# A four-layer graph network on one core: node product table in seven steps through three places in PSUM, transposes copied in two parts, final update bank by bank

## The chip, the cores and the metric

The kernel runs on 1 core of one Trainium2 chip. The metric is the device time of one execution in microseconds. A core has a matrix engine (TensorE, PE in the profile, with PEld for its weight loads), a vector engine (VectorE, DVE), an activation engine (ScalarE, ACT), a general one (GpSimd, POOL) and a sequencer that issues transfers (SyncE, SP). Each runs its own program in order. They wait for one another on semaphores. Matrix products are written to PSUM, which this kernel uses as eight banks of 512 float32 columns over 128 partitions. The other tiles lie in SBUF.

## The reference

3125 nodes with 16 features and 103125 edges go through four graph layers, each followed by `x = layernorm(x + layer(x))`. The edges are sorted by target. The change touches the last layer alone:

```python
row, col = src, dst
x_j = x[col]
m = silu(einsum('ei,ej,ijh->eh', x_j, edge_attr_8, W_msg_tp) / sqrt(16 * 8))
m = m @ W_msg_lin / 4
agg = segment_sum(m, row, 3125)
u = silu(einsum('ni,nh,ihk->nk', x, agg, W_upd_tp) / 16)
u = u @ W_upd_lin / 4
x = layernorm(x + (x + u))
```

The three layers before it are a mean of the edge features by target, a relational convolution in two parts with 8 relations, and a hyperbolic convolution with 230 relations. They take the first 2300 us of the span.

## The kernel before

The kernel is one straight program with loops over 62 groups of 13 tiles of 128 edges. The order on every engine is the order in which it is written. Nothing is planned or rescheduled. The stages of the last layer follow each other as below. Line numbers are those of the kernel before.

**Node table.** The message needs, for each edge, the product of its target's features with the weights W_msg_tp. The kernel forms this product once for each node. PE transposes the node features `xc` in 25 blocks of 128 nodes (L1907). The result is 16 partitions x 3200 columns, in banks 0 to 6 of `acc`. DVE copies all of it to SBUF (`nodeT`, L1534). PE then multiplies 49 windows of 128 nodes, which start 64 nodes apart, by `wz_sb` (16 x 128), each window into 128 columns of PSUM (L1915). An fp32 matmul stands in the trace as two instructions, so 49 windows are 98. The 6272 columns don't fit into seven banks, so there are two rounds, of 28 and of 21 windows (ZROUND = 28), both from bank 0 on.

Each value of this table z is kept as three bf16 parts, so that later matmuls can run in bf16. Four operations of a round make them: ACT casts PSUM to the high part (L802), DVE subtracts it from PSUM, which gives `z_rest` in float32 (L1538), ACT casts that to the middle part (L804), and DVE subtracts again for the low part (L1541). PE's second round waits for the first L1538, since that is the last reader of PSUM.

```python
for r, (u0, u1) in enumerate(((0, ZROUND), (ZROUND, ZWIN))):
    act.wait_ge(s_zps, r + 1)
    nc.scalar.copy(z_part[0][...], acc[:, 0:(u1 - u0) * P]).then_inc(s_zhigh, 1)
    act.wait_ge(s_zrest, r + 1)
    nc.scalar.copy(z_part[1][...], z_rest[...]).then_inc(s_zmid, 1)
```

**Edge loop.** All engines wait until both rounds are done (`s_zlow`). Then for each of the 62 groups PE picks table rows by one-hot matmuls (L1935), DVE multiplies by the edge attributes and sums (L1584, L1594), ACT applies silu and makes one-hot matrices (L813 to L834), POOL splits the message in three parts (L718 to L723), DVE spreads them (L1563), and PE adds them up by source node in PSUM (L1672). The change leaves this loop alone. SP issues the loads of the edge loop and of the node features by block (`x_b`) while the node table is made.

**Final update.** The sums of 3200 nodes are laid out as four blocks of 100 partitions, each partition with 8 nodes. For each block PE makes `y_ps` (100 x 2048, four banks, four fp32 matmuls of 512 columns, L1990), DVE multiplies it by the block's sums (L1622) and adds over 16 neighbours in the column order (L1626). Between two blocks stands a full handshake: DVE finishes its sum, sets a tick (L1621), and only then does PE start the next block. After the four blocks follow silu on ACT, two small products on PE, the residual, the layer norm on DVE and the store.

`link(...)` is a helper that makes DVE wait for its own instruction before it goes on. `to_tensor(...)` raises `s_topose` for PE and waits for `s_posed`, and `operand_ready()` is PE's wait for `s_topose`.

Of the kernel before, what the change touches and what calls it, by code (L numbers as in the profile page):

```python
# [47 lines left out]
D = 16  # L48
# [4 lines left out]
BANK = 512  # L53
# [58 lines left out]
LO8 = 8  # L112
BLK8 = P * NW // LO8
HALF8 = BLK8 // 2
ZWIN = 49
ZROUND = 28
WIN64 = 64
PB = 100
NBT = BLK8 // PB
LD = LO8 * D  # L120


def build(nc, x, dst, src, src_flat, dst_flat, first_flat, tile_first, tile_first0, attr16, attr8, rel230, rel8, m1, root1, b1, m2,
# [15 lines left out]
    with ctx:  # L139
        def sb(name, shape, dt=F32):  # L140
            return ctx.enter_context(nc.sbuf_tensor(name, shape, dt))

        def sem(name):
            return ctx.enter_context(nc.semaphore(name))
# [42 lines left out]
        tick = sb("tick", [P, 1])  # L187
# [6 lines left out]
        wz_sb = sb("wz_sb", [D, P])  # L194
# [10 lines left out]
        upd_sb = node_work[:, 0:LO8 * D * D]  # L205
# [2 lines left out]
        w_node = sb("w_node", [P, NW])  # L208
        node_space = sb("node_space", [P, NW, P])
        nodeT = node_space[0:D, :, :]  # L210
        x_b = sb("x_b", [PB, NBT, LD])
        s_wide = {n: sb("n_" + n, [P, NBT * LO8]) for n in ("a", "b", "c", "d", "e", "f", "g", "h")}

# [3 lines left out]
        acc = psum[:, 0:7 * BANK]  # L217
# [23 lines left out]
        z_part = [weights_big[:, 0:ZWIN * P // 2].bitcast(BF16)]  # L241
# [3 lines left out]
        z_rest = big[:, late:late + ZWIN * P]  # L245
# [19 lines left out]
        sums_s, x_bT, u_bT = finals[0], finals[4], finals[5]  # L265
        agg_b, v_b, u_b, y_prod, out_b = [finals[i][0:PB, :] for i in (1, 2, 3, 6, 7)]
# [7 lines left out]
        for ph in ("l1a", "l1b"):  # L274
            n = ON_CHIP[ph]
# [19 lines left out]
        n = ON_CHIP[ph]  # L295
# [71 lines left out]
        s_topose = sem("node_operand_for_tensor")  # L367
        s_posed = sem("node_product_ready")
# [47 lines left out]
        s_pre = sem("message_sum_ready")  # L416
        s_silu = sem("message_silu_ready")
        s_hot8 = sem("src_low_one_hot_ready")
        s_spread = sem("spread_message_ready")
        s_rest = sem("message_rest_ready")  # L420
        s_mid = sem("message_mid_ready")
# [310 lines left out]
        def _(act):  # L732
# [67 lines left out]
            for r, (u0, u1) in enumerate(((0, ZROUND), (ZROUND, ZWIN))):  # L800
                act.wait_ge(s_zps, r + 1)
                nc.scalar.copy(z_part[0][:, u0 * P:u1 * P], acc[:, 0:(u1 - u0) * P]).then_inc(s_zhigh, 1)  # L802
                act.wait_ge(s_zrest, r + 1)
                nc.scalar.copy(z_part[1][:, u0 * P:u1 * P], z_rest[:, u0 * P:u1 * P]).then_inc(s_zmid, 1)  # L804
            act.wait_ge(s_zlow, 2)

            def silu(q, h):
                n = (SUB[h][1] - SUB[h][0]) * D
# [45 lines left out]
        def _(dve):  # L854
            V = nc.vector
# [489 lines left out]
            def to_tensor(ins):  # L1345

                give(ins)
                taken()
# [119 lines left out]
            for q, row in enumerate(STACK):  # L1468
                last = V.tensor_copy(tan_stack[:, :, row:row + K1], tan_part[:, q % 3, :, :])
# [26 lines left out]
            def rest_of_network(near_path):  # L1496
# [39 lines left out]
                for r, (u0, u1) in enumerate(((0, ZROUND), (ZROUND, ZWIN))):  # L1536
                    dve.wait_ge(s_zhigh, r + 1)
                    V.tensor_tensor(z_rest[:, u0 * P:u1 * P], acc[:, 0:(u1 - u0) * P], z_part[0][:, u0 * P:u1 * P],  # L1538
                                    ALU.subtract).then_inc(s_zrest, 1)
# [3 lines left out]
                dve.wait_ge(s_zlow, 2)  # L1543

                def window_hots(q, g, h, s, i):
                    k0, k1 = SUB[h]
# [70 lines left out]
                to_tensor(V.tensor_copy(sums_s, acc_src))  # L1617
                link(V.tensor_scalar(agg_b, acc[0:PB, BANK:BANK + NBT * LD], lin, None, ALU.mult))
                link(V.tensor_copy(x_bT, acc[:, 2 * BANK:2 * BANK + NBT * PB]))
                for bt in range(NBT):  # L1620
                    to_tensor(V.memset(tick[:, :], 0.0))  # L1621
                    link(V.tensor_tensor(y_prod.rearrange("p (l k h) -> p l k h", l=LO8, k=D),  # L1622
                                         y_ps.rearrange("p (l k h) -> p l k h", l=LO8, k=D),
                                         agg_b[:, bt * LD:(bt + 1) * LD].rearrange("p (l h) -> p l h", l=LO8)[:, :, None, :
                                                                        ].to_broadcast([PB, LO8, D, D]), ALU.mult))
                    link(V.reduce_sum(v_b[:, bt * LD:(bt + 1) * LD], y_prod.rearrange("p (c h) -> p c h", h=D), AX_X))  # L1626
# [30 lines left out]
        def _(pe):  # L1657
            M = nc.tensor
# [152 lines left out]
            def operand_ready():  # L1811
                turn[0] += 1
                pe.wait_ge(s_topose, turn[0])
# [85 lines left out]
            def rest_of_network(near_path):  # L1899
# [8 lines left out]
                last.then_inc(s_posed, 1)  # L1908
                operand_ready()
                nodes = nodeT[0:D, :, :].rearrange("p w e -> p (w e)")  # L1910
                for r, (u0, u1) in enumerate(((0, ZROUND), (ZROUND, ZWIN))):
                    if r:
                        pe.wait_ge(s_zrest, r)
                    for u in range(u0, u1):
                        last = M.matmul(acc[:, (u - u0) * P:(u - u0 + 1) * P], nodes[:, u * WIN64:u * WIN64 + P], wz_sb[:, :],  # L1915
                                        start=True, stop=True)
                    last.then_inc(s_zps, 1)
                pe.wait_ge(s_zlow, 2)
                clear(1)

                def first_windows(g):
# [65 lines left out]
                for bt in range(NBT):  # L1987
                    operand_ready()
                    for c in range(4):
                        last = M.matmul(y_ps[:, c * BANK:(c + 1) * BANK], x_bT[:, bt * PB:(bt + 1) * PB],  # L1990
                                        upd_sb[:, c * BANK:(c + 1) * BANK], start=True, stop=True)
                    last.then_inc(s_posed, 1)
# [94 lines left out]
```

## Time and profile before

| What | Value |
|---|---|
| Median of 3 runs | 2996.43 us (2995.28 to 2996.64) |
| The profiled execution, its own time | 2994.64 us |
| Its span in the trace | 2992.8 us |
| PE busy | 2566.3 us (86%) |
| DVE busy | 2266.1 us (76%) |
| ACT busy | 1820.1 us (61%) |
| POOL busy | 1545.0 us (52%) |
| Mean granted clock of TensorE | 0.937 of full |

The busy times are averages over stages with different limits. They say little about one stage. Three views tell more. The chain of waits follows the last instruction back to what released it, step by step. The table of stretches gives for any piece of the span what each engine did and which clock TensorE was granted (1.00 is its upper level of 2.4 GHz, 0.50 its lower of 1.2 GHz, a number between them a mix in time). The timeline gives single instructions in order of start. The node table stands at 2307 to 2354 us of the span, the edge loop at 2354 to 2937, the final update at 2937 to 2990.

### The profile page before, as it was taken

The numbers are of one execution on the slowest core, as the hardware profiler recorded it, in microseconds if no ns is written. First come the engines' busy times: TensorE is split into PE (matmuls) and PEld (weight loads), VectorE is DVE, ScalarE is ACT, GpSimd is POOL, SyncE is SP. The second block draws the span as 40 slices with busy tenths as digits, with TensorE's granted clock in tenths as the row PEclk, the third lists the DMA queues.
The fourth block names the chain that finished last, engine by engine and source line by source line (L and its number), as shares of the span: only waits on it lengthen the run. The fifth ranks groups of instructions, "written<-read, shape, count | busy, mean of one in ns | idle before, by whom it ended". The sixth has DMA issues, their size and how long they took to land.

```text
span 2992.8 us, 79206 instructions
## 1 busy us (share of the span) xinstructions
PE 2566.3 (86%) x26124; PEld 2178.0 (73%) x26125; DVE 2266.1 (76%) x5453; ACT 1820.1 (61%) x3904; POOL 1545.0 (52%) x1710
## 2 busy tenths in 40 slices
PE   0759999996999999995768889898886699999995
PEld 0649999993788888885338888898885566666662
DVE  8876666664777777773558888888885699999995
ACT  0027777761455555540337777777773699999990
POOL 0017777771667777770026666666661144444440
PEclk9979999997999999997989999999997799999998
DMA  4013211111222211110871111111112122222220
GB/s 161 0 28 82 48 37 37 37 31 45 49 45 47 47 33 33 30 25 10 349 300 37 33 36 33 36 33 36 32 32 74 68 95 92 93 95 91 91 74 4
DMA packets 126910, 191.45 MB, mean 64 GB/s; under 512 B 44660, under 2 KB 103500, under 8 KB 123128
## 3 DMA queue, kind: packets, MB, share of 16 engines
q1 hardware_dynamic: 85176, 176.32, 18.2%
q0 software_dynamic: 41664, 14.30, 4.9%
q8 instruction: 31, 0.51, 0.1%
q14 instruction: 39, 0.32, 0.0%
HBM read 141.04 MB, written 49.47 MB: 64 GB/s over the span
## 4 chain that ended last, share of the span: by engine, by line
DVE 32%; PE 26%; issue 17%; POOL 9%; DMA 8%; ACT 5%; DVEq 3%; ACTq 0%; SPq 0%; POOLq 0%
PE acc L1692 14%; POOL rows L687 9%; DVE edge_keys L1563 7%; PE acc L1672 7%; DMA rows<-x_table,gather_row 4%; DVE big L1584 4%; DVE rows L1125 3%; DMA t_table<-big 3%; DVE big L1602 2%; ACT L784 2%; DVE big L1137 2%; DVE moving L1177 1%; PE acc L1874 1%; PE acc L1850 1%; DVE big L1046 1%
## 5 line engine op out<-in xcount | busy, mean ns | idle before, releaser
L1692 PE MATMUL acc<-big 128*128 128x144 bf16 (+1 forms) x10044 | 908.9, 254 | 133.4 <-DVE big L1050 95.5
L1692 PEld LDWEIGHTS acc<-big 128*128 128x128 bf16 x10044 | 796.1, 103 | 226.2 <-issue 98.9
L749 ACT ACTIVATE node_work<-count,edge_keys 128x128 bf16<-128x128 f32 x2418 | 725.6, 387 | 35.4 <-PE acc L1672 15.6
L687 POOL DMA_INDIRECT rows<-t_table,gather_row x496 | 477.1, 962 | 257.3 <-issue 130.0
L1672 PE MATMUL acc<-select,hot_lane 128*128 128x32 f32 (+2 forms) x4836 | 573.0, 277 | 22.5 <-DVE select L1255 21.9
L1672 PEld LDWEIGHTS acc<-select,hot_lane 128*128 128x128 f32 x4836 | 562.3, 194 | 29.3 <-issue 27.5
L687 POOL DMA_INDIRECT rows<-h_table,src_node x434 | 448.4, 1033 | 214.0 <-issue 120.6
L755 ACT ACTIVATE hot_lane<-node_work 128x1664 f32<-128x1664 bf16 x186 | 296.0, 1591 | 420.7 <-PE acc L1672 418.5
L687 POOL DMA_INDIRECT rows<-x_table,gather_row x372 | 358.4, 964 | 270.8 <-DMA x_table<-xc 157.8
L1672 PE MATMUL acc<-big,edge_keys 128*128 128x400 bf16 x2418 | 430.6, 333 | 21.7 <-DVE edge_keys L1563 21.6
L1090 DVE TENSOR_TENSOR big<-acc,hot_window 128x432 f32<-128x432 f32 (+2 forms) x496 | 295.4, 604 | 186.5 <-PE acc L1692 159.4
L1672 PEld LDWEIGHTS acc<-big,edge_keys 128*128 128x128 bf16 x2418 | 230.1, 98 | 187.5 <-issue 33.1
L718 POOL TENSOR_TENSOR edge_keys<-msg,edge_keys 128x112 f32<-128x112 f32 x124 | 145.9, 1176 | 393.0 <-ACT edge_keys L813 393.0
L1706 PE MATMUL acc<-big 128*128 128x136 bf16 x3720 | 253.3, 234 | 0.0
L1706 PEld LDWEIGHTS acc<-big 128*128 128x128 bf16 x3720 | 248.6, 105 | 0.0
L826 ACT ACTIVATE node_space<-count_c,src_blk 128x400 bf16<-128x400 bf16 x434 | 231.8, 614 | 3.0 <-DVE moving L1541 3.0
L1110 DVE TENSOR_REDUCE rows<-big 128x48 f32<-128x432 f32 (+1 forms) x372 | 219.2, 617 | 0.0
L1563 DVE TENSOR_TENSOR edge_keys<-edge_keys 128x896 bf16<-128x896 bf16 x372 | 213.4, 627 | 0.0
L1046 DVE TENSOR_SCALAR big<-big,part_c 128x896 bf16<-128x896 bf16 (+2 forms) x558 | 207.8, 410 | 6.2 <-DMA big<-rel_rows 6.1
L1008 DVE TENSOR_TENSOR hot_small<-count,edge_keys 128x26 f32<-128x26 f32 x248 | 45.8, 185 | 174.8 <-DMA rows<-x_table,gather_row 147.0
L834 ACT ACTIVATE big<-node_space 128x2800 bf16<-128x2800 bf16 x62 | 157.0, 2533 | 0.0
L1137 DVE TENSOR_TENSOR big<-acc,h_row 128x408 f32<-128x408 f32 x248 | 121.2, 509 | 39.3 <-DVE select L1255 26.2
(339 smaller groups left out, 3112.7 us busy)
## 6 DMA issues: line engine op xcount, KB each, us to landing
t_table<-big SPq DMA_DIRECT2D x25, 1840.0 KB, 6.5
hot_lane<-near_rows SPq DMA_DIRECT2D x62, 416.0 KB, 3.5
hot_lane<-window_rows SPq DMA_DIRECT2D x62, 416.0 KB, 3.5
big<-lane_rows SPq DMA_DIRECT2D x62, 224.0 KB
big<-lane_rows SPq DMA_DIRECT2D x62, 192.0 KB, 3.2
big<-lane_rows SPq DMA_DIRECT2D x62, 160.0 KB
big<-rel_rows SPq DMA_DIRECT2D x62, 160.0 KB
rows<-t_table,gather_row POOLq DMA_INDIRECT x496
```

The costliest lines, as they stand in the source:

```text
L687: nc.gpsimd.indirect_dma_start(out=rows[:, s, k, 0:dim], out_offset=None, in_=table, in_offset=bass.IndirectOffsetOnAxis(ap=row[:, t:t + 1 ...
L749: last = nc.scalar.activation(lane_far[:, k * P:(k + 1) * P], count[:, 0:P], ACT.Abs, scale=-1.0, bias=dst_key[:, bass.ds(g * G + k, 1)])
L755: nc.scalar.activation(hot_lane[:, s, :, :].rearrange("p k e -> p (k e)"), lane_far, ACT.Relu, bias=1.0, scale=-1.0).then_inc(s_lanehot[ph ...
L826: last = nc.scalar.activation(away[:, k * BLK8:(k + 1) * BLK8], count_c[:, :], ACT.Abs, scale=-1.0, bias=src_blk8[:, bass.ds(g * G + k, 1)])
L1046: return V.tensor_scalar(hot_T[ph][s][c], lane_row[ph][s], part_c[:, c:c + 1], None, ALU.is_equal)
L1090: V.tensor_tensor(picked(ph, s, j), gathered(ph, s, j).rearrange("p t (d w) -> p t d w", w=WPC), hot_window[:, s, k0:k1, :][:, :, None, :] ...
L1110: V.reduce_sum(to, picked(ph, s, j), AX_X).then_inc(s_row[ph], 1)
L1137: V.tensor_tensor(times_w(m, k1 - k0), selected(m).rearrange("p t (o i) -> p t o i", i=F), h_row[:, s, k0:k1, :][:, :, None, :].to_broadca ...
L1563: last = V.tensor_tensor(spread[h][i][:, 0:n * P].rearrange(by, l=LO8, d=D), hot_low[h][:, 0:n * P].rearrange(by, l=LO8, d=D), part_l3[h][ ...
L1672: return M.matmul(to, lanes, mv, start=False, stop=False, skip_group_check=True)
L1692: last = M.matmul(to[:, k - k0, :], hot_T[ph][s][c][:, k * P:(k + 1) * P], x_part[ph][i][:, c * XW[ph]:(c + 1) * XW[ph]], start=(c == 0 an ...
L1706: last = M.matmul(to[:, k - k0, :], hot_R[s][c][:, k * P:(k + 1) * P], w_sel[i][:, at0:at0 + WX], start=(c == 0 and i == 0), stop=(c == RC ...
```

## The change

The node table is made in seven steps of 8 windows, the last of 1. Step r writes to the slot r mod 3 of two banks each. PE may be three steps ahead of the subtraction that reads PSUM last. ACT and DVE interleave: the high part of step r, then the middle part of step r - 1, and on DVE the rest of step r, then the low part of step r - 1. The transposed features are copied in two parts: DVE takes the first 12 blocks (1536 columns, three banks) as soon as these are transposed, ACT the other 13. PE's first step waits for DVE's part, its second for ACT's.

In the final update the four blocks become sixteen pieces q, one bank each. PE may write bank q once DVE's product of piece q - 4 has been read. DVE does product q, then sum q - 1, in 512 columns each, with waits on semaphores in place of `link`. The waits that end the stage are the same as before.

```diff
-ZROUND = 28
+ZSTEP = 8
+ZSTEPS = [(u, min(u + ZSTEP, ZWIN)) for u in range(0, ZWIN, ZSTEP)]
+ZSLOTS = 3
+ZOUT = len(ZSTEPS)
+NW_A = 12
+        def z_ps(r, n):
+            return acc[:, (r % ZSLOTS) * 2 * BANK:(r % ZSLOTS) * 2 * BANK + n * P]
...
 # ACT
+            act.wait_ge(s_posed_t, 1)
+            nc.scalar.copy(nodeT_flat[:, NW_A * P:], acc[0:D, NW_A * P:NW * P]).then_inc(s_nodeT_a, 1)
+            def z_mid(r):
+                u0, u1 = ZSTEPS[r]
                 act.wait_ge(s_zrest, r + 1)
                 nc.scalar.copy(z_part[1][:, u0 * P:u1 * P], z_rest[:, u0 * P:u1 * P]).then_inc(s_zmid, 1)
+            for r, (u0, u1) in enumerate(ZSTEPS):
+                act.wait_ge(s_zps, r + 1)
+                nc.scalar.copy(z_part[0][:, u0 * P:u1 * P], z_ps(r, u1 - u0)).then_inc(s_zhigh, 1)
+                if r:
+                    z_mid(r - 1)
+            z_mid(ZOUT - 1)
...
 # DVE
-                V.tensor_copy(nodeT[0:D, :, :].rearrange("p w e -> p (w e)"), acc[0:D, 0:NW * P]).then_inc(s_topose, 1)
+                V.tensor_copy(nodeT_flat[:, 0:NW_A * P], acc[0:D, 0:NW_A * P]).then_inc(s_nodeT, 1)
+                for r, (u0, u1) in enumerate(ZSTEPS):
+                    dve.wait_ge(s_zhigh, r + 1)
+                    V.tensor_tensor(z_rest[:, u0 * P:u1 * P], z_ps(r, u1 - u0), z_part[0][:, u0 * P:u1 * P],
+                                    ALU.subtract).then_inc(s_zrest, 1)
+                    if r:
+                        z_low(r - 1)
+                z_low(ZOUT - 1)
...
-                for bt in range(NBT):
-                    to_tensor(V.memset(tick[:, :], 0.0))
-                    link(V.tensor_tensor(y_prod..., y_ps..., agg_b[:, bt * LD:(bt + 1) * LD]..., ALU.mult))
-                    link(V.reduce_sum(v_b[:, bt * LD:(bt + 1) * LD], y_prod..., AX_X))
+                V.memset(tick[:, :], 0.0).then_inc(s_topose, 1)
+                for q in range(4 * NBT):
+                    bt, c = q // 4, q % 4
+                    dve.wait_ge(s_yps, q + 1)
+                    if q >= 4:
+                        dve.wait_ge(s_vb, q - 3)
+                    V.tensor_tensor(y_prod[:, c * BANK:(c + 1) * BANK]..., ALU.mult).then_inc(s_yprod, 1)
+                    if q:
+                        v_sum(q - 1)
+                v_sum(4 * NBT - 1)
...
 # PE
+                    if w == NW_A - 1:
+                        last.then_inc(s_posed, 1)
+                last.then_inc(s_posed_t, 1)
+                pe.wait_ge(s_nodeT, 1)
+                for r, (u0, u1) in enumerate(ZSTEPS):
+                    if r == 1:
+                        pe.wait_ge(s_nodeT_a, 1)
+                    if r >= ZSLOTS:
+                        pe.wait_ge(s_zrest, r - ZSLOTS + 1)
...
+                operand_ready()
+                for q in range(4 * NBT):
+                    bt, c = q // 4, q % 4
+                    if q >= 4:
+                        pe.wait_ge(s_yprod, q - 3)
+                    M.matmul(y_ps[:, c * BANK:(c + 1) * BANK], x_bT[:, bt * PB:(bt + 1) * PB],
+                             upd_sb[:, c * BANK:(c + 1) * BANK], start=True, stop=True).then_inc(s_yps, 1)
```

The order of instructions on PE from the transposes to the start of the edge loop, before. `xc` holds the node features, `node_space` the transposed ones, and `z_rest_ready` is raised by DVE's first subtraction:

```order
L1907 MATMUL acc<-ident,xc 16x128 [waits node_operand_for_tensor]
L1907 MATMUL acc<-ident,xc 16x128 x24
L1915 MATMUL acc<-wz_sb,node_space 128x128 [waits node_operand_for_tensor]
L1915 MATMUL acc<-wz_sb,node_space 128x128 x27
L1915 MATMUL acc<-wz_sb,node_space 128x128 [waits z_rest_ready]
L1915 MATMUL acc<-wz_sb,node_space 128x128 x20
L1669 MATMUL acc<-zeros 128x512 [waits z_low_ready]
```

The same place now (the pair of rows that ends it comes twice more, and a single window after that):

```order
L1948 MATMUL acc<-ident,xc 16x128 [waits node_operand_for_tensor]
L1948 MATMUL acc<-ident,xc 16x128 x24
L1959 MATMUL acc<-wz_sb,node_space 128x128 [waits early_node_features_transposed]
L1959 MATMUL acc<-wz_sb,node_space 128x128 x7
L1959 MATMUL acc<-wz_sb,node_space 128x128 [waits late_node_features_transposed]
L1959 MATMUL acc<-wz_sb,node_space 128x128 x15
L1959 MATMUL acc<-wz_sb,node_space 128x128 [waits z_rest_ready]
L1959 MATMUL acc<-wz_sb,node_space 128x128 x7
```

PE's 49 windows stood in two runs with one wait for DVE between them. Now 24 windows come before the first such wait, and each later wait asks for a subtraction three steps back.

DVE in the final update, before. `node_product_ready` is raised by PE after four banks, and `vector_step` is DVE's wait for its own instruction before:

```order
L1619 COPY big<-acc 128x400 [waits vector_step]
L1621 MEMSET tick 128x1 [waits vector_step]
L1622 TENSOR_TENSOR big<-acc,big 100x2048 [waits node_product_ready]
L1626 TENSOR_REDUCE big<-big 100x128 [waits vector_step]
L1621 MEMSET tick 128x1 [waits vector_step]
```

DVE in the final update now, up to the place from which the last two rows alternate to the end:

```order
L1647 COPY big<-acc 128x400 [waits vector_step]
L1653 MEMSET tick 128x1 [waits vector_step]
L1659 TENSOR_TENSOR big<-acc,big 100x512 [waits update_product_bank_ready] x2
L1651 TENSOR_REDUCE big<-big 100x32 [waits update_product_times_sum_ready]
L1659 TENSOR_TENSOR big<-acc,big 100x512 [waits update_product_bank_ready]
L1651 TENSOR_REDUCE big<-big 100x32 [waits update_product_times_sum_ready]
```

A product now comes between each product and its own sum, and the tick between blocks is gone.

## Rows read from the trace of the kernel before

**Rows 1.** Chain of waits over the node table: start us, us, engine, tile, line
```profile
2307.54 4.27 PE acc L1907 x25
2311.83 3.49 DVE node_space L1534
...
2315.36 10.70 PE acc L1915 x56
...
2326.09 3.15 ACT weights_big L802
...
2329.34 3.90 DVE big L1538
...
2333.28 9.34 PE acc L1915 x42
...
2350.53 2.97 DVE moving L1541
...
2353.52 0.63 ACT node_space L826
```

**Rows 2.** Chain of waits over the final update, same columns
```profile
2940.27 3.69 PE acc L1990 x8
...
2943.98 2.30 DVE big L1622
...
2946.31 2.30 DVE big L1626
...
2948.78 5.30 PE acc L1990 x8
...
2976.81 2.30 DVE big L1626
```

**Rows 3.** Groups by line and shape, 2307:2353.5: form, count, busy us, mean ns, idle before
```profile
L1538 DVE TENSOR_TENSOR big<-acc,weights_big 128x3584 f32<-128x3584 f32 x1 | 3.9, 3892 | 14.0 <-ACT weights_big L802 14.0
...
L802 ACT CAST weights_big<-acc 128x3584 bf16<-128x3584 f32 x1 | 3.1, 3145 | 19.8 <-PE acc L1915 19.8
...
L1538 DVE TENSOR_TENSOR big<-acc,weights_big 128x2688 f32<-128x2688 f32 x1 | 3.0, 2956 | 4.7 <-ACT weights_big L802 4.7
...
L802 ACT CAST weights_big<-acc 128x2688 bf16<-128x2688 f32 x1 | 2.4, 2398 | 6.2 <-PE acc L1915 6.2
```

**Rows 4.** Table of stretches, node table: length, busy of each engine, PEclk, DMA, GB/s
```profile
2309.50:2310.50 1.00, 1.00 (x7) 0.68 (x6) 0.00 (x0) 0.00 (x0) 0.00 (x0) 0.57 0.71 80
2310.50:2311.50 1.00, 1.00 (x11) 0.83 (x10) 0.00 (x0) 0.00 (x0) 0.00 (x0) 1.00 0.10 4
...
2316.50:2317.50 1.00, 1.00 (x10) 1.00 (x9) 0.00 (x0) 0.00 (x0) 0.00 (x0) 0.84 0.92 340
...
2324.00:2326.10 2.10, 2.05 (x10) 1.76 (x9) 0.00 (x0) 0.01 (x1) 0.00 (x0) 0.50 0.00 0
```

**Rows 5.** Timeline of DVE where old waits are met: start us, us, line, form
```profile
2359.03 1.08 DVE L1594 TENSOR_REDUCE rows<-big 128x112 f32<-128x896 f32 x1
2360.02 0.64 DVE L1573 TENSOR_SCALAR select<-hot_lane,part 128x1664 bf16<-128x1664 bf16 x1
```

**Rows 6.** Timeline of DVE in the layer norm, each linked to the one before
```profile
2984.45 0.69 DVE L1632 SCALAR_TENSOR_TENSOR big<-x_b,big 100x512 f32<-100x512 f32 x1
2985.18 0.69 DVE L1639 TENSOR_REDUCE n_a<-big 100x32 f32<-100x512 f32 x1
```

**Rows 7.** Table of stretches, final update
```profile
2940.20:2944.00 3.80, 3.68 (x8) 1.25 (x8) 0.03 (x2) 0.00 (x0) 0.00 (x0) 1.00 0.00 0
2944.00:2948.70 4.70, 0.00 (x0) 0.00 (x0) 4.60 (x3) 0.00 (x0) 0.00 (x0) 0.99 0.00 0
2948.70:2952.20 3.50, 3.42 (x5) 1.29 (x6) 0.02 (x1) 0.00 (x0) 0.00 (x0) 0.52 0.00 0
```

**Rows 8.** Table of stretches, hyperbolic layer's table and the edge loop
```profile
1480.00:1500.00 20.00, 13.82 (x68) 6.21 (x69) 10.56 (x23) 8.79 (x19) 1.36 (x5) 1.00 0.98 412
...
2370.00:2900.00 530.00, 513.80 (x4494) 345.54 (x4492) 530.00 (x1095) 488.04 (x810) 236.06 (x346) 1.00 0.29 92
```

More of the change, by code:

```diff
@@ L210, in build @@
         nodeT = node_space[0:D, :, :]
+        nodeT_flat = nodeT.rearrange("p w e -> p (w e)")
         x_b = sb("x_b", [PB, NBT, LD])
@@ L418, in build @@
         s_hot8 = sem("src_low_one_hot_ready")
+        s_posed_t = sem("late_node_features_in_psum")
+        s_nodeT_a = sem("late_node_features_transposed")
+        s_nodeT = sem("early_node_features_transposed")
+        s_yps = sem("update_product_bank_ready")
+        s_yprod = sem("update_product_times_sum_ready")
+        s_vb = sem("update_sum_ready")
         s_spread = sem("spread_message_ready")
@@ L798, in _ @@
             function(s_["d"][:, :], s_["c"][:, :], ACT.Sqrt)
-            for r, (u0, u1) in enumerate(((0, ZROUND), (ZROUND, ZWIN))):
-                act.wait_ge(s_zps, r + 1)
-                nc.scalar.copy(z_part[0][:, u0 * P:u1 * P], acc[:, 0:(u1 - u0) * P]).then_inc(s_zhigh, 1)
+            act.wait_ge(s_posed_t, 1)
+            nc.scalar.copy(nodeT_flat[:, NW_A * P:], acc[0:D, NW_A * P:NW * P]).then_inc(s_nodeT_a, 1)
+            def z_mid(r):
+                u0, u1 = ZSTEPS[r]
                 act.wait_ge(s_zrest, r + 1)
                 nc.scalar.copy(z_part[1][:, u0 * P:u1 * P], z_rest[:, u0 * P:u1 * P]).then_inc(s_zmid, 1)
-            act.wait_ge(s_zlow, 2)
+            for r, (u0, u1) in enumerate(ZSTEPS):
[4 more added lines that the diff above has]
+            z_mid(ZOUT - 1)
+            act.wait_ge(s_zlow, ZOUT)
             def silu(q, h):
@@ L1533, in rest_of_network, with z_low @@
                 to_tensor(V.memset(tick[:, :], 0.0))
-                V.tensor_copy(nodeT[0:D, :, :].rearrange("p w e -> p (w e)"), acc[0:D, 0:NW * P]).then_inc(s_topose, 1)
+                V.tensor_copy(nodeT_flat[:, 0:NW_A * P], acc[0:D, 0:NW_A * P]).then_inc(s_nodeT, 1)
                 dve.wait_ge(s_attr8, 16)
[L1536 to L1539, printed above, removed]
+                def z_low(r):
+                    u0, u1 = ZSTEPS[r]
                     dve.wait_ge(s_zmid, r + 1)
@@ L1619, in rest_of_network, with v_sum @@
                 link(V.tensor_copy(x_bT, acc[:, 2 * BANK:2 * BANK + NBT * PB]))
-                for bt in range(NBT):
-                    to_tensor(V.memset(tick[:, :], 0.0))
[L1622 to L1626, printed above, removed]
+                def v_sum(q):
+                    bt, c = q // 4, q % 4
+                    dve.wait_ge(s_yprod, q + 1)
+                    V.reduce_sum(v_b[:, bt * LD + c * 2 * D:bt * LD + (c + 1) * 2 * D],
+                                 y_prod[:, c * BANK:(c + 1) * BANK].rearrange("p (c h) -> p c h", h=D), AX_X).then_inc(s_vb, 1)
+                V.memset(tick[:, :], 0.0).then_inc(s_topose, 1)
[4 more added lines that the diff above has]
+                        dve.wait_ge(s_vb, q - 3)
+                    V.tensor_tensor(y_prod[:, c * BANK:(c + 1) * BANK].rearrange("p (l k h) -> p l k h", l=2, k=D),
+                                    y_ps[:, c * BANK:(c + 1) * BANK].rearrange("p (l k h) -> p l k h", l=2, k=D),
+                                    agg_b[:, bt * LD + c * 2 * D:bt * LD + (c + 1) * 2 * D
+                                          ].rearrange("p (l h) -> p l h", l=2)[:, :, None, :].to_broadcast([PB, 2, D, D]), ALU.mult
+                                    ).then_inc(s_yprod, 1)
+                    if q:
+                        v_sum(q - 1)
+                v_sum(4 * NBT - 1)
+                dve.wait_ge(s_vb, 4 * NBT)
                 to_act(V.memset(tick[:, :], 0.0))
@@ L1907, in rest_of_network @@
                     last = M.transpose(acc[0:D, w * P:(w + 1) * P], xc[:, w, :], ident[:, :])
[L1908 to L1913, printed above, removed]
+                    if w == NW_A - 1:
[7 more added lines that the diff above has]
+                        pe.wait_ge(s_zrest, r - ZSLOTS + 1)
                     for u in range(u0, u1):
-                        last = M.matmul(acc[:, (u - u0) * P:(u - u0 + 1) * P], nodes[:, u * WIN64:u * WIN64 + P], wz_sb[:, :],
-                                        start=True, stop=True)
+                        last = M.matmul(z_ps(r, u1 - u0)[:, (u - u0) * P:(u - u0 + 1) * P],
+                                        nodeT_flat[:, u * WIN64:u * WIN64 + P], wz_sb[:, :], start=True, stop=True)
                     last.then_inc(s_zps, 1)
-                pe.wait_ge(s_zlow, 2)
+                pe.wait_ge(s_zlow, ZOUT)
                 clear(1)
@@ L1986, in rest_of_network @@
                 last.then_inc(s_posed, 1)
[L1987 to L1992, printed above, removed]
+                operand_ready()
+                for q in range(4 * NBT):
+                    bt, c = q // 4, q % 4
+                    if q >= 4:
+                        pe.wait_ge(s_yprod, q - 3)
+                    M.matmul(y_ps[:, c * BANK:(c + 1) * BANK], x_bT[:, bt * PB:(bt + 1) * PB],
+                             upd_sb[:, c * BANK:(c + 1) * BANK], start=True, stop=True).then_inc(s_yps, 1)
                 operand_ready()
```

2 lines of the change are left out of this document (1 added, 1 removed).

## The prediction, made before the changed kernel ran

> **What bounds the kernel now.** I read three views: the chain of waits over the two stages that the change touches, then the stretches of the same pieces for TensorE's clock, then groups and timelines for the price of one instruction.
>
> Between 2307.5 and 2353.5 us the chain goes from engine to engine, and no two long steps overlap on it: transposes 4.27, DVE's copy 3.49, PE 10.70, ACT 3.15, DVE 3.90, PE 9.34, and so on to the last subtraction, which ends at 2353.50 [rows 1]. Only there does the edge loop begin. The final update has the same form, four times over: PE, product, sum, tick. The first block starts at 2940.27 and the last sum ends at 2979.11 [rows 2]. The two stages are 46.0 and 38.8 us long, and serial hand-over is what bounds them. The 583 us of edge loop between them have DVE busy 530.00 of 530.00 us [rows 8]. The change adds nothing to that loop.
>
> **Node table, prices.** DVE needs 3892 ns for 3584 columns and 2956 for 2688 [rows 3]. The difference over 896 columns is 1.045 ns a column, with a fixed part of 0.15 us. A step of 1024 columns is then 1.22 us. ACT's casts, 3145 and 2398 ns, give 0.834 ns a column and 0.16 us fixed, so 1.01 us a step [rows 3]. PE's second round took 9.34 us for 21 windows at the lower clock [rows 1]. Less an estimated 0.2 us until the last result is out, that is 0.435 us a window (0.445 with it). At the upper clock 10 instructions went through in 1 us until the clock fell [rows 4], which with the other rows gives about 0.21 us a window.
>
> Where DVE's wait is for something done long ago, the next instruction starts a little before the last one ends: a reduction of 1.08 us from 2359.03 ends at 2360.11, and the next starts at 2360.02 [rows 5]. I take 0.08 us off each instruction of the pipelined stages.
>
> **Node table, the copy.** DVE's copy of 3200 columns leaves the path. Twelve of the 25 transposes are done near 2309.5, DVE's 1536 columns take 1.75 us, and that ends near 2311.3, before PE's last transpose at 2311.81. ACT's 1664 columns take 1.55 us from there, until 2313.4. PE's first step (8 windows) covers this. So PE starts the windows at 2311.83 in place of 2315.36.
>
> **Node table, the clock.** This is the unknown. TensorE rose to 1.00 near 2310.4, during the transposes. It fell to 0.50 near 2317.2, in the midst of back-to-back windows, and stayed there although PE worked 2.05 of 2.10 us at 2324 [rows 4]. I take it that the windows don't keep the clock up now either, and that it falls at the same moment, 2317.2. Then PE does steps 0, 1 and 2 at the upper clock: ends at 2313.5, 2315.3, 2317.0. Step 3 needs the first subtraction. ACT's first cast runs 2313.8 to 2314.8 and the subtraction 2314.9 to 2316.1, in time. The other 25 windows cost 25 x 0.435 = 10.9 us, so PE ends at 2328.1, and step 5 is out at 2327.7. Behind that stand ACT's cast (2328.8), the rest (2330.0), the low part of step 4 (2331.1), the rest of the one-window step (2331.3), the low part of step 5 (2332.5) and the last (2332.7). That ends 20.8 us before 2353.5.
>
> Bounds: were the clock low from 2311.8 on, 48 windows put step 5 at 2332.9, the end at 2337.9, and the gain at 15.6. Were it high throughout, DVE would be the bound: 14 instructions over 2 x 6272 columns, 13.1 us and 14 x 0.07, from 2314.9 to about 2329.2, a gain of 24.3.
>
> The Trainium skill (TensorE: Matmul & The Clock Gate, What's actually happening) says that the clock follows how busy PE has been and that sustained activity releases it. By that rule the back-to-back windows would run at the upper clock and the end would be the 2329.2 above. The trace disagrees: the stretch at 2324 is busy and at 0.50.
>
> The transfers of this stage don't matter: they are over by 2324 (0.00 of the queues busy), and the edge loop now starts at 2332.7.
>
> **Final update, prices.** A DVE instruction over 512 columns takes 0.69 us, and 0.73 from start to start where each waits for the one before [rows 6]. The new order puts another instruction between a product and its sum, so the wait is met when it comes up: 0.61 us from start to start. PE's first block took 3.69 us for four banks at the upper clock [rows 2, 7], that is 0.86 a bank if the last result takes 0.25 to come out, and 0.92 at most. At the lower clock a bank is twice that, 1.71. The second block bears this out: in its first 3.5 us, nearly all at the lower clock, five of its eight instructions began [rows 7].
>
> **Final update, the sum.** The first bank is out at 2941.37 and the second at 2942.2. DVE's first product runs beside this. The second starts at 2942.25, and from it 30 x 0.61 + 0.69 us lead to 2961.2. PE needs 0.86 for DVE's 1.22 a bank and may be four banks ahead, so it isn't waited for. The gain is 2979.1 - 2961.2 = 17.9 us. If the overlap of 0.08 isn't there and the gap of the linked instructions is, the end is 3.3 us later.
>
> The clock stayed at 0.99 for the 4.7 us in which PE idled and had fallen when it came back: 0.52 at 2948.7 [rows 7]. Now PE's gaps are about 0.4 us. In the hyperbolic layer's table, where PE waits bank by bank too, it was busy 13.82 of 20.00 us and kept 1.00 [rows 8], about the 70% that it has here. A short fall would be covered by the banks that PE is ahead. The tail after the sums stays at the lower clock as before, since PE is done at about 2956.
>
> The Trainium skill has a rule against this part (TensorE: Matmul & The Clock Gate, A second HAM failure mode): a PE that idles briefly while cycling through PSUM banks swings between its clocks. The table stage with its 1.00 doesn't show that.
>
> **Total.** 20.8 + 17.9 = 38.7 us. The profiled execution took 2994.64 us, 1.79 under the median of the runs (2996.43). 2994.64 - 38.7 = 2955.9, and with these 1.8 us the forecast for the median is 2957.7 us.
>
> **Rivals.**
> A. The clock in the node table is low from the start, because DVE's copy no longer stands between the transposes and the windows, or because the fall comes earlier. For it: nothing held the clock after 2310.4 but transposes. Against it: the rise came before the windows start. It gives 5.2 us back: 2962.9.
> B. The windows keep the upper clock, and DVE is the bound. The gain is 3.5 us larger: 2954.2. Against it stands the busy stretch at 0.50 [rows 4]. The first rule of the Trainium skill named above would have it so.
> C. TensorE drops to its lower clock in the final update and stays. Then 16 banks take 27.4 us, the last is out at 2967.9, and three DVE instructions follow (2.0 us) to 2970: 8.8 us later, 2966.5. Against it: PE would then be busy all the time, as in the second block, where the clock came back after about 3.5 us [rows 7]. The second rule of the Trainium skill named above points this way.
> D. Slower. The edge loop starts with its engines at other offsets to each other and settles in a longer cycle. The place is the loop of 583.1 us, and it decides from 7.7% on, since that gives back the 38.7 us and 6 more: 2996.4 + 6 = 3002 and over. Against it: DVE works 530.00 of 530.00 us there [rows 8], so its own instructions set the cycle, and they are the same.
> The change might also not do what it says if some wait kept the old order. The order on PE shows 24 windows before the first wait for DVE, so I give that nothing of its own.
>
> **Chances.** Forecast 0.65, A 0.13, B 0.08, C 0.12, D 0.02. The forecast's own range is 2954 to 2961, with the 3.3 us of DVE's gaps in it and a microsecond on the other side. B adds nothing below 2953. A lies within 2963, and C at 2966.5. I set the range from 2952 to 2967. A difference of 0.2%, 6 us, is about what a measurement of this kernel can tell from no change. All cases but D are more than 25 us faster. Faster 0.97, same 0.01, slower 0.02.
>
> **What would show it.** In the changed profile the windows start at about 2311.9 with no copy between. TensorE's clock falls near 2317. The last low part ends at about 2332.7, and ACT's first distance instruction follows. The edge loop is 583 us long. In the final update DVE's 32 instructions stand without gaps, some 20 us from first to last, at a clock of 1.00 for PE. The prediction is wrong if PE's windows wait for DVE at the lower clock, if DVE's short instructions cost more than 0.15 us of fixed time, or if the loop is longer.

## The result, and the profile after

The changed kernel takes 2958.22 us (median of 4 runs, 2957.24 to 2958.74), the kernel before 2996.41 us in the same set. The ratio is 0.9871, with a 95% interval of 0.9858 to 0.9884. The forecast was 2957.7 us. The profiled execution took 2958.74 us with a span of 2956.9, which is 35.9 us less than the first trace of before.

The chain of waits over the node table of the changed kernel, with start, length, engine, tile and line, answers to [rows 1]:

```profile
2311.74 2.74 PE acc L1948 x12
...
2314.50 1.76 DVE node_space L1556
...
2316.30 16.31 PE acc L1959 x96
...
2332.63 1.02 ACT weights_big L823
...
2333.68 1.23 DVE big L1566
```

The chain rests on PE for 16.31 us without a break, where before it went to and fro between PE, DVE and ACT. DVE's half of the copy starts after 12 transposes, which took 2.74 us, and PE waits 0.34 us for it after its last one. From the first transpose (2311.74) to the start of the edge loop (2337.62) it is 25.9 us, and 46.0 before.

The timeline of DVE and ACT in one of the seven steps and at the start of the next, both on the clock's lower level, and of PE at the stage's end:

```profile
2325.81 1.01 ACT L823 CAST weights_big<-acc 128x1024 bf16<-128x1024 f32 x1 [1.46 <-PE acc L1959]
2326.72 1.05 ACT L820 CAST moving<-big 128x1024 bf16<-128x1024 f32 x1
2326.85 1.23 DVE L1566 TENSOR_TENSOR big<-acc,weights_big 128x1024 f32<-128x1024 f32 x1 [1.01 <-ACT weights_big L823]
2327.99 1.21 DVE L1562 TENSOR_TENSOR moving<-big,moving 128x1024 bf16<-128x1024 f32 x1
2329.22 1.01 ACT L823 CAST weights_big<-acc 128x1024 bf16<-128x1024 f32 x1 [1.46 <-PE acc L1959]
...
2337.62 2.07 PE L1710 MATMUL acc<-zeros 128*128 128x512 f32 x2 [4.60 <-DVE moving L1562]
```

The casts are 3.41 us apart (2325.81, 2329.22), which is PE's time for 8 windows at its lower clock. ACT waits 1.46 us for PE in each of the three full steps at this level, so PE bounds the stage there. At the end PE waits 4.60 us for the low parts. The table of stretches shows the clock: length, PE, PEld, DVE, ACT, POOL, then PEclk, DMA, GB/s. It answers to [rows 4]:

```profile
2314.00:2315.00 1.00, 1.00 (x9) 0.73 (x7) 0.50 (x1) 0.00 (x0) 0.00 (x0) 0.75 0.45 49
...
2320.00:2321.00 1.00, 1.00 (x12) 1.00 (x11) 0.73 (x1) 0.83 (x1) 0.00 (x0) 1.00 1.01 418
2321.00:2322.00 1.00, 1.00 (x9) 1.00 (x8) 0.78 (x1) 1.00 (x2) 0.00 (x0) 0.66 0.85 330
2322.00:2323.00 1.00, 1.00 (x6) 1.00 (x6) 1.00 (x2) 0.74 (x2) 0.00 (x0) 0.50 0.63 221
```

The clock rose near 2314.5 and fell near 2321.3. Between the two PE was busy but for the 0.34 us above.

The timeline of the final update, where [rows 2] were:

```profile
2922.66 15.75 PE L2036 MATMUL acc<-node_work,big 128*100 128x512 f32 x32 [1.52 <-DVE tick L1653]
2923.80 0.69 DVE L1659 TENSOR_TENSOR big<-acc,big 100x512 f32<-100x512 f32 x1 [1.20 <-PE acc L2036]
2924.66 0.69 DVE L1659 TENSOR_TENSOR big<-acc,big 100x512 f32<-100x512 f32 x1 [0.17 <-PE acc L2036]
2925.27 0.68 DVE L1651 TENSOR_REDUCE big<-big 100x32 f32<-100x512 f32 x1
2925.86 0.68 DVE L1659 TENSOR_TENSOR big<-acc,big 100x512 f32<-100x512 f32 x1
...
2943.36 0.63 ACT L753 ACTIVATE big<-big 100x512 f32<-100x512 f32 x1 [33.64 <-DVE tick L1668]
```

DVE's instructions follow each other every 0.60 us, though each is 0.68 long. From PE's first matmul to silu it is 20.7 us, and 39.0 before (2940.27 to 2979.26).

What the two traces say together, in us:

| Piece | Before | After | Difference |
|---|---|---|---|
| Up to the first transpose | 2307.5 | 2311.7 | +4.2 |
| Node table | 46.0 | 25.9 | -20.1 |
| Edge loop and the sums behind it | 586.7 | 585.0 | -1.7 |
| Final update | 39.0 | 20.7 | -18.3 |
| Rest of the span | 13.5 | 13.5 | 0.0 |

The two stages give 38.4 us, against 38.2 between the medians. The first and third row are of unchanged code, and the controls say what they are.

### The profile page after: what moved, and what is told of

Its sections match the earlier page's. It is cut to its first block, busy times and chain, and to the rows that moved or that the text cites. A ratio compares the mean times of both kernels' runs of the same rounds, so it can differ in the third digit from the quotient of the medians.

```text
span 2956.9 us, 79260 instructions
## 1 busy us (share of the span) xinstructions
PE 2562.1 (87%) x26124; PEld 2176.1 (74%) x26125; DVE 2269.6 (77%) x5484; ACT 1823.0 (62%) x3915; POOL 1509.0 (51%) x1710
## 4 chain that ended last, share of the span: by engine, by line
DVE 33%; PE 25%; issue 18%; POOL 8%; DMA 8%; ACT 5%; DVEq 3%; ACTq 0%; SPq 0%; POOLq 0%
PE acc L1733 14%; POOL rows L701 8%; DVE edge_keys L1591 7%; PE acc L1713 7%; DMA rows<-x_table,gather_row 4%; DVE big L1612 4%; DVE rows L1147 4%; DMA t_table<-big 3%; ACT L798 2%; DVE big L1630 2%; DVE big L1159 2%; DVE moving L1199 1%; PE acc L1915 1%; PE acc L1891 1%; DVE big L1068 1%
## 5 line engine op out<-in xcount | busy, mean ns | idle before, releaser
L1713 PE MATMUL acc<-select,hot_lane 128*128 128x32 f32 (+2 forms) x4836 | 573.2, 277 | 24.0 <-DVE select L1277 23.8
L701 POOL DMA_INDIRECT rows<-h_table,src_node x434 | 411.5, 948 | 247.2 <-issue 115.0
```

Of the source, the lines that this page charges most:

```text
L701: nc.gpsimd.indirect_dma_start(out=rows[:, s, k, 0:dim], out_offset=None, in_=table, in_offset=bass.IndirectOffsetOnAxis(ap=row[:, t:t + 1 ...
L1713: return M.matmul(to, lanes, mv, start=False, stop=False, skip_group_check=True)
```

## The experiments

**The two parts alone.** e1 keeps the new node table and has the old final update; e2 the other way round.

```diff
 # e1: against the changed kernel (e2 is the mirror image, with the old node table)
-                for q in range(4 * NBT): ...        # on DVE and on PE
+                for bt in range(NBT): ...           # the four blocks with their ticks
```

> The node table as changed, the final update as before. If the two gains are those that the two traces show stage by stage, the time falls by the table's 20.1 us (46.0 us from the first transpose to the start of the edge loop, 25.9 now): 2976.3 us, and the first transpose to the edge loop takes 25.9 us in its trace. Rival: most of the gain came from how the edge loop or the layers ahead happened to run in the one execution; then this kernel lies more than 3 us from 2976.3.

> The final update as changed, the node table as before. By the stage times (38.8 us before, 20.6 now from the first matmul of the update to the end of the last sum) the time falls by 18.2 us: 2978.2 us, and with e1 the two gains add up to that of the whole change, 38.2 us. Rival: the same as for e1, or a clock that depends on what the table did; then the two gains don't add up within 2 us.

e1 took 2974.5 us (ratio to before 0.9929, 0.9912 to 0.9946), e2 2977.41 us (0.9937, 0.9920 to 0.9953). The kernel before had 2995.8 us on that chip. The gains are 21.3 and 18.4 us, sum 39.7, against 38.2 for the whole; the expected 2976.3 and 2978.2 are 1.8 and 0.8 us off. Each interval is some 10 us wide, so the medians alone show two gains of about 20 us and no more. The traces are sharper: e1's table takes 25.8 us and e2's update 20.7 (2942.47 to 2963.16), as in the changed kernel. The gains are those of the two stages, and they add up within the noise.

**One copy in place of two.**

```diff
-NW_A = 12
+NW_A = NW
-            act.wait_ge(s_posed_t, 1)
-            nc.scalar.copy(nodeT_flat[:, NW_A * P:], acc[0:D, NW_A * P:NW * P]).then_inc(s_nodeT_a, 1)
...
-                    if r == 1:
-                        pe.wait_ge(s_nodeT_a, 1)
```

> The changed kernel, but DVE copies all 25 transposed blocks at once, and PE's windows wait for that. The windows start 3.2 us later. Theory 1, by which TensorE's clock falls at a fixed time after the transposes (5.4 us after their end in both traces): PE also has 3.2 us less at its upper clock, so its windows end some 6 us later and the time is 2964 us. Theory 2, by which the clock falls some time after the windows begin: only the late start counts, 3.2 us, 2961.4 us.

Measured 2964.6 us, with runs from 2961.23 to 2966.46; the changed kernel has 2958.2. That lies on theory 1's 2964, but by chance: the table took 33.8 us in the trace, 7.9 more than 25.9, and neither theory gave that. The stretches of e3 say why:

```profile
2312.00:2313.00 1.00, 1.00 (x10) 0.62 (x7) 0.00 (x0) 0.00 (x0) 0.00 (x0) 1.00 0.10 5
...
2315.00:2316.00 1.00, 0.00 (x0) 0.00 (x0) 1.00 (x1) 0.00 (x0) 0.00 (x0) 0.54 0.68 152
2316.00:2317.00 1.00, 0.41 (x2) 0.41 (x3) 0.54 (x1) 0.00 (x0) 0.00 (x0) 0.50 0.99 356
```

The clock fell near 2315.1, while PE still waited for the copy, and no window ran at the upper clock. The last transpose had ended 2.1 us earlier, at 2313.03, and not 5.4 us as in the two traces that I had. So the fall has no fixed distance from the transposes, against theory 1, and here it came before the first window, against theory 2. The split copy is worth its 3.3 us of start, and the windows that it brings under the upper clock. The second trace of the changed kernel (c2, below) had the clock up for as short a time as e3. Its table took 28.3 us, 5.5 less than e3's: the 3.3 of start, and 2.1 in the windows (19.14 us against 21.27), which had 2.4 us at the upper clock.

**Each sum behind its own product.**

```diff
-                    if q:
-                        v_sum(q - 1)
-                v_sum(4 * NBT - 1)
+                    v_sum(q)
```

> The changed kernel, but in the final update each sum stands directly behind its own product on DVE, so each of the 32 instructions waits for the one before. Theory: the order hides DVE's wait for itself (0.594 us from start to start in the changed kernel, 0.73 in linked instructions of the same width), so the update is 32 x 0.13 = 4.2 us longer and the time 2962.4 us. Rival: the two orders cost the same, since DVE finishes each instruction anyway: 2958.2 us.

Measured 2960.51 us (runs from 2957.0 to 2961.7, too wide to tell from 2958.2). The trace does tell:

```profile
2925.49 0.69 DVE L1651 TENSOR_REDUCE big<-big 100x32 f32<-100x512 f32 x1
2926.09 0.68 DVE L1659 TENSOR_TENSOR big<-acc,big 100x512 f32<-100x512 f32 x1
2926.81 0.69 DVE L1651 TENSOR_REDUCE big<-big 100x32 f32<-100x512 f32 x1
...
2946.09 0.63 ACT L753 ACTIVATE big<-big 100x512 f32<-100x512 f32 x1 [37.09 <-DVE tick L1666]
```

From product to its sum it is 0.72 us, from a sum to the next product 0.60. Only the 16 sums wait for the instruction before, not all 32. That gives 16 x 0.12 = 1.9 us, and the update took 22.5 us against 20.7. The order does hide DVE's wait for itself, for a little under half of the 4.2 us that I expected.

**All 128 rows in the window matmuls.**

```diff
-        wz_sb = sb("wz_sb", [D, P])
+        wz_sb = sb("wz_sb", [P, P])
...
+            nc.gpsimd.memset(node_space[:, :, :], 0.0).then_inc(s_wzero, 1)   # behind the last gather
...
+            act.wait_ge(s_wzero, 2)      # before ACT's copy; the same wait on DVE before its own
...
-                                        nodeT_flat[:, u * WIN64:u * WIN64 + P], wz_sb[:, :], ...
+                                        node_flat[:, u * WIN64:u * WIN64 + P], wz_sb[:, :], ...   # all 128 partitions
```

> The changed kernel, but the 49 window matmuls of the node table use all 128 rows of the array: rows 16 to 127 of the transposed features and of the weights are zero (GpSimd clears them while it idles, the weights come padded). The products are the same and each matmul streams as many columns as before. Theory: TensorE's clock falls although it works back to back because these matmuls use 16 rows, as in every trace so far; with all rows the granted clock stays at 1.00, DVE bounds the stage, and it takes 22.6 us instead of 25.9: 2954.9 us. Rival: the fall has nothing to do with the rows (it follows the transposes, or the clock falls after some time whatever runs); then the clock is at 0.50 for the second half of the windows again, 25.9 us and 2958.2 us.

Measured 2954.32 us (runs from 2952.89 to 2955.24), table 22.5 us. The theory holds to 0.6 us. PE, DVE and ACT in e5's timeline:

```profile
2314.18 11.22 PE L1963 MATMUL acc<-wz_sb,node_space 128*128 128x128 f32 x98 [0.37 <-DVE node_space L1560]
...
2323.64 1.22 DVE L1570 TENSOR_TENSOR big<-acc,weights_big 128x1024 f32<-128x1024 f32 x1
2324.77 1.21 DVE L1566 TENSOR_TENSOR moving<-big,moving 128x1024 bf16<-128x1024 f32 x1
2324.89 1.04 ACT L823 CAST moving<-big 128x1024 bf16<-128x1024 f32 x1 [0.25 <-DVE big L1570]
...
2332.11 2.07 PE L1714 MATMUL acc<-zeros 128*128 128x512 f32 x2 [6.71 <-DVE moving L1566]
```

The same 98 instructions take 11.22 us in place of 16.72. The granted clock was 1.00 in every stretch from 2313 to 2329. The clearing took GpSimd 2.77 us and was done 40 us before DVE's copy (2268.72, 2312.38), so it delays nothing. DVE now works without a gap, and PE waits 6.71 us for it at the end. The final update was 22.2 us in this trace; the controls explain it.

**Thirteen steps of four windows**, without and with the added rows (e6, e7).

```diff
-ZSTEP = 8
+ZSTEP = 4
-ZSLOTS = 3
+ZSLOTS = 6
...
-            return acc[:, (r % ZSLOTS) * 2 * BANK:(r % ZSLOTS) * 2 * BANK + n * P]
+            return acc[:, (r % ZSLOTS) * ZSTEP * P:(r % ZSLOTS) * ZSTEP * P + n * P]
...
-                    if r == 1:
+                    if r == 3:          # one bank a step; step 3 is the first in ACT's banks
```

> The changed kernel with 13 steps of 4 windows in six places of one bank each. Theory: at the lower clock PE bounds the stage, and what remains behind its last full step (5.0 us with steps of 8) shrinks with the step to 2.9 us: the stage takes 23.8 us instead of 25.9, 2956.1 us. Rival: the 12 further instructions on each of DVE and ACT cost more than that (0.15 us fixed each, 1.8 us): no gain, 2958.2 us or slower.

> All 128 rows as in e5 and 13 steps of 4 windows as in e6. Theory: with the clock up DVE is the bound, so the shorter steps help at the start and at the end (1.4 us earlier start) and cost 12 x 0.07 us between: 21.8 us for the stage, 2954.1 us. Rival: if the clock falls all the same, the stage is as in e6, 23.8 us and 2956.1 us.

e6 took 2954.86 us (2952.07 to 2955.49), e7 2953.41 us (2952.23 to 2953.66). The tables took 23.5 and 21.6 us, expected 23.8 and 21.8. Smaller steps shorten what is left behind the last step: PE waits 2.57 us at the end of e6's table, and 4.60 in the changed kernel. The runs of e6 and e7 overlap, so what the rows add to the small steps is shown by the stages alone.

**Two places in PSUM.**

```diff
-ZSLOTS = 3
+ZSLOTS = 2
```

> The changed kernel with two places in PSUM instead of three. Theory: at the lower clock PE needs 3.4 us for a step and the first subtraction of a step is done 2.3 us after the step, so two places never make PE wait there; at the upper clock (1.7 us a step) PE waits some 0.6 us a step for the first few, and the stage is about 1 us longer: 26.9 us and 2959.2 us. Rival: the third place carries the overlap; then PE waits in every step and the stage is 4 us or more longer, 2962 us or over.

Measured 2958.28 us (2957.65 to 2959.08), which can't be told from the changed kernel. Its table took 27.7 us, 1.8 more than 25.9 and not 1. The timeline shows one wait of PE, and none at the lower clock:

```profile
2312.74 3.83 PE L1959 MATMUL acc<-wz_sb,node_space 16*128 16x128 f32 x32 [0.39 <-DVE node_space L1556]
2317.21 14.07 PE L1959 MATMUL acc<-wz_sb,node_space 16*128 16x128 f32 x66 [0.65 <-DVE big L1566]
```

The wait of 0.65 us falls into time at the upper clock, so it costs twice: itself, and windows that run later at the lower clock. That is 1.3 of the 1.8 us; the rest is not explained. The third place is not what carries the overlap.

**The added rows in the kernel before.** It has the same edits as e5, on the two rounds of the old table.

> The kernel before the change, with all 128 rows in the window matmuls (the added ones zero). Theory from e5: the clock doesn't fall in the first run of 28 windows, which takes some 6.4 us instead of 10.7. The 7.2 us in which PE then idles do bring it down, so the second run of 21 windows starts low and rises after 3.5 us: 6.6 us instead of 9.3. Together 7 us less: 2989.3 us. Rival: in e5 something else of the seven steps held the clock; then nothing changes here, 2996.3 us.

Measured 2990.65 us (2988.15 to 2993.27, ratio 0.9976, 0.9965 to 0.9987) beside 2997.87 us for before. That is 7.2 us less, as expected, but the interval reaches from 4 to 10, so I look at the trace:

```profile
2306.72 5.50 PE L1909 MATMUL acc<-ident,xc 128*16 128x128 f32 x25 [17.20 <-DVE tick L1534]
2315.80 8.15 PE L1917 MATMUL acc<-wz_sb,node_space 128*128 128x128 f32 x56 [3.57 <-DVE node_space L1536]
2331.18 7.54 PE L1917 MATMUL acc<-wz_sb,node_space 128*128 128x128 f32 x42 [7.23 <-DVE big L1540]
```

The stage took 42.9 us, against 46.0 and 47.6 in the two traces of before. The two rounds took 15.7 us together where the first trace of before has 20.0, and the transposes 5.50 where it has 4.27. The theory was wrong on the first round, in size and in reason: it took 8.15 us, not 6.4, because the clock did fall. The stretches show it:

```profile
2315.00:2316.00 1.00, 0.20 (x1) 0.20 (x2) 0.74 (x1) 0.00 (x0) 0.00 (x0) 1.00 0.91 338
2316.00:2317.00 1.00, 1.00 (x7) 1.00 (x7) 0.00 (x0) 0.00 (x0) 0.00 (x0) 0.57 1.08 446
...
2319.00:2320.00 1.00, 1.00 (x9) 1.00 (x8) 0.00 (x0) 0.00 (x0) 0.00 (x0) 0.72 1.01 403
2320.00:2321.00 1.00, 1.00 (x12) 1.00 (x11) 0.00 (x0) 0.00 (x0) 0.00 (x0) 1.00 1.03 393
```

PE had idled 3.57 us before the round. The clock was at 1.00 when the round began, at 0.50 from 2316.1 and at 1.00 again from 2319.6 on, with PE busy. In the second round it rose near 2336.6, 5.4 us after the start and not 3.5. A busy stretch of windows with 16 rows never brought the clock back in any trace; with 128 rows both did. But the rows do not keep a fall away behind such a gap: in e5, e7 and c3, where none came, PE had idled less than 0.4 us.

**Controls.** The kernel before profiled again, the changed kernel once more, and e7 beside it on the same chip.

> The kernel before, profiled a second time. Theory: the layers ahead of the last one take a time that differs by some us between executions of the same code (2307.2 to 2311.7 us until the transposes in ten traces so far), so this one falls within 2306 and 2313 and not always on the 2307.5 of the first trace. Rival: the changed kernels start the last layer later because of the change; then this one is at 2307.5 within 0.3 again.

> The changed kernel again, beside the next one on the same chip. 2958.2 us; its table stage 25.9 us if the clock falls some 6.8 us after its rise, as in the traces in which the windows follow the transposes at once.

> The best version so far again (all 128 rows, 13 steps of 4 windows), to measure it against the changed kernel on the same chip: 2953.4 us, 4.3 us under the changed kernel by the stage times (25.9 and 21.6 us). Rival: the difference between the two was that between two chips or two sets of runs; then they are within 2 us.

c1's transposes begin at 2308.86. Over the fourteen traces of this study this moment lies between 2306.72 and 2311.74, the kernels with old and new tables mixed: 2307.5, 2310.4, 2306.7 and 2308.9 with the old. The two traces of the changed kernel alone have 2311.74 and 2308.77. So the +4.2 us of the first table is a spread between executions of the same code.

The edge loop's last additions took 6.76 us in nine traces and 8.44 in five. Before's first trace had 8.44, the changed kernel's 6.76, and that is the -1.7 us. e7, which has the new table too, had 8.44. It is the clock again: it was at 0.65 of full from 2927 to 2931 in before, and at 1.00 in the same additions of the changed kernel. The additions in these two traces, before first, and then stretches of them:

```profile
2927.96 8.44 PE L1672 MATMUL acc<-big,edge_keys 128*128 128x400 bf16 x39 [2.03 <-DVE edge_keys L1563]
...
2912.03 6.76 PE L1713 MATMUL acc<-big,edge_keys 128*128 128x400 bf16 x39 [2.03 <-DVE edge_keys L1591]
...
2927.00:2931.00 4.00, 3.04 (x10) 1.41 (x11) 2.22 (x5) 0.00 (x0) 0.00 (x0) 0.65 0.00 0
...
2914.00:2918.80 4.80, 4.80 (x31) 2.88 (x28) 0.00 (x0) 0.00 (x0) 0.00 (x0) 1.00 0.00 0
```

In e1 and e5 it dipped just behind them, at the start of the final update. DVE's first two products of e5's update then wait for PE 2.12 and 0.70 us, in place of 1.20 and 0.17, and the update lasted 22.2 us:

```profile
2918.97 0.69 DVE L1663 TENSOR_TENSOR big<-acc,big 100x512 f32<-100x512 f32 x1 [2.12 <-PE acc L2040]
2920.36 0.69 DVE L1663 TENSOR_TENSOR big<-acc,big 100x512 f32<-100x512 f32 x1 [0.70 <-PE acc L2040]
```

c2 took 2958.73 us (2956.40 to 2959.11) and c3 2953.57 us (2952.23 to 2955.81), with 0.9865 (0.9849 to 0.9881) and 0.9850 (0.9834 to 0.9867) of before. The best version is 5.2 us faster than the changed kernel (expected 4.3), and the runs don't overlap, so the rival is out. c2's table was 28.3 us and not 25.9, though, and its clock is why (two rows of its timeline, then two of its stretches):

```profile
2308.77 4.60 PE L1948 MATMUL acc<-ident,xc 128*16 128x128 f32 x25 [17.21 <-DVE tick L1555]
2313.33 19.14 PE L1959 MATMUL acc<-wz_sb,node_space 16*128 16x128 f32 x98
...
2312.00:2313.00 1.00, 1.00 (x10) 0.76 (x9) 1.00 (x1) 0.00 (x0) 0.00 (x0) 0.85 0.05 2
...
2315.00:2316.00 1.00, 1.00 (x10) 1.00 (x9) 0.00 (x0) 0.58 (x1) 0.00 (x0) 0.85 0.92 247
```

The windows took 19.14 us where the first trace had 16.72. The clock rose near 2312.3 and fell near 2315.7 with PE busy. So the moment of the fall, on which the forecast put a fixed place, moves between executions of the same kernel. In ten traces with 16 rows the clock stayed up for 6.8 us in six, and for 3.4 us in four (e2, e3, and the two controls c1 and c2). What decides between the two stays open. With 128 rows e5, e7 and c3 stood at 22.5, 21.6 and 21.6 us, with no fall while the windows ran.

## Why the prediction was right

- **What bounds the stages.** Serial hand-over did. e1 and e2 show the two gains apart.
- **The copy.** Windows began 0.33 us after the last transpose; I had taken nothing. I had put the first 12 transposes at 2.0 us, and they took 2.74. The counts in a table of stretches run high, since an instruction over an edge stands in both: in the first trace of before they add up to 33 for the 25 transposes. e3 shows that splitting the copy is worth 3.3 us of start.
- **The node table.** Forecast 20.8 us, measured 20.1 in the two traces. PE's rate at the lower clock, 3.41 us for 8 windows, is 0.426 each, and I took 0.435. At the upper clock the first two casts are 1.78 us apart, which is 0.22 a window and not 0.21. The tail after the last full step was 5.0 us, as worked out. Of the missing 0.7 us the later start of the windows is 0.3 and their own time 0.4.
- **The clock in the table.** The forecast placed the fall 5.4 us after the transposes because the one trace of before had it there. The changed kernel's first trace agreed (2315.97 and 2321.3), but e3 and c2 show that this was one of two places. The row was read rightly and used too firmly. In c2 the second half of rival A's condition came true: the fall came earlier, 2.3 us after the transposes. It gave back 2.4 us and not A's 5.2, since the windows still had 2.4 us at the upper clock. Against the 46.0 of the first trace c2's gain is 17.7 us, between A's 15.6 and the forecast's 20.8. Like against like the gain hardly depends on it, as the old table also takes longer then: 20.1 us where the clock stayed up for 6.8 us, and 19.3 (47.6 and 28.3) where it did for 3.4.
- **Rival B.** The windows do not keep the upper clock with 16 rows, in all ten traces, though PE is busy. With 128 rows they do where they follow the transposes at once (e5, e7, c3). The Trainium skill (TensorE: Matmul & The Clock Gate, What's actually happening) ties the clock to how busy PE has been. The busy time in these traces does not decide it alone, since both kinds of window fill PE's time wholly. e5's gain of 3.4 us in the stage is B's 3.5, so DVE's bound was worked out rightly.
- **The final update.** Forecast 17.9 us, measured 18.3. DVE's spacing was 0.60 us against 0.61 assumed from [rows 5]. PE's clock was 1.00 until PE was done at 2938.4, so rival C didn't come about, nor did the clock stay low in the other nine traces with the new update. The profile has PE busy for 14.96 of the 15.40 us from 2923, and not for 70% as in the table that I compared it with, so that comparison was no ground for it. The price of DVE's gaps was added wrongly: 30 x 0.12 is 3.6 us and not 3.3, which moves no bound by more than 0.3. Where the clock dipped at the start of the update, in e5, the banks that PE was to be ahead were not there yet, and DVE waited: 22.2 us, 1.5 more, a sixth of C's price.
- **Rival D.** The edge loop did not settle in another cycle: 584.4 to 586.7 us in all fourteen traces, and it falls in two groups, 584.4 to 585.2 and 586.5 to 586.7, by the clock in its last additions.
- **The number.** 2957.7 against 2958.22 is closer than the working deserves. The table's 0.7 us too much and the update's 0.4 too little nearly cancel, and executions of one kernel differ by 2.4 us in the table alone. The mechanism held; the last microsecond is luck.

## What to carry to other kernels

Where a chain hands a large tile from engine to engine, the gain of cutting it can be worked out from two shapes of each operation in one trace, which give the price of a column and the fixed part; here it came within a microsecond a stage. A size that depends on TensorE's clock should be read from more than one execution, since its moment moves between them. And where PE is busy at its lower clock with few rows in use, padding the rows with zeros is worth a try. It cost PE nothing here: a microsecond at 1.00 holds the same 12 instructions with 16 rows (2320 in the changed kernel) and with 128 (2320 in e9). With it and steps of half the size the kernel came to 2953.4 us.

## What the runs showed of the hardware that was not expected

- The 98 fp32 matmul instructions of the windows took 16.4 to 21.3 us with 16 rows in use and 11.2 us with 128, at a granted clock of 0.50 for most of the time in the first case and of 1.00 in the second.
- With 128 rows in use the clock came back from 0.50 to 1.00 during windows that followed an idle gap (e9, 3.8 and 5.4 us after their start); with 16 rows it did not in stretches of 9.3 to 21.3 us.
- Two DVE instructions of 512 columns, each 0.68 us long, start 0.60 us apart where the second waits for something older, and 0.72 apart where it waits for the first.
- Code that did not change differed by up to 5.0 us in 2310 between executions, and by up to 2.3 us in the 585 of the edge loop, of which 1.7 by where TensorE's clock dipped.
